# Graph network kernel on one Trainium2 core: the node MLP tiles are moved from phases of their own into the edge loops

### What does this kernel compute?

```python
h = relu(layernorm(x))
x = x + conv(h, src, dst)                    # scaled h[src] summed by dst
h = relu(layernorm(x))
n = _ln(_mlp(h, node_enc))                   # 64 wide
e = _ln(_mlp(edge_attr, edge_enc))
for s in range(2):
    ce = concatenate([e, n[src], n[dst]])
    e = e + _ln(_mlp(ce, edge_blk[s]))
    agg = segment_sum(e, dst)
    n = n + _ln(_mlp(concatenate([n, agg]), node_blk[s]))
out = x + _mlp(n, dec)
```

### What was edited?

The last 192 rounds of each loop are taken in 12 groups of 16, and in each group one node tile is worked on by pieces, one piece per round, on all three engines. A tile is 512 nodes from the lower half and 512 from 5,844 higher, so that a group of 16 rounds finishes the upper nodes of one tile. The thirteenth tile is worked on after the loop, by itself (`nodes_again`). In `edge_step`, TensorE's piece stands behind the sums, the turn and the second matmul of the older rounds, and ahead of the new round's first matmul; in `first_layer` it stands at the end of the round. One PSUM bank goes to the node tiles, so `hps` in `first_layer` and `tps` in `edge_step` have one bank in place of two. Each step has tables of its own, and the node state and x go through DRAM by transfers that ScalarE issues. In setup, a test is added to the one that chooses between 392 and 496 rounds: each chunk of 512 edges must have moved far enough in the node numbers; where it has not, 496 rounds are run and all 13 tiles come after the loop. In `first_layer` the bias rows of all six MLPs are prepared, in place of three.

The core of the diff:

```diff
-HALF = 6656
-NODES = 2 * HALF
+NODE_TILE = 512
+NT = 13
+UPPER = N_NODES - NT * NODE_TILE
+NODES = 2 * NT * NODE_TILE
 HI = NODES // P
-NT = HALF // 512
+LATE = 16
+BEHIND = 5
 PAD_NODE = N_NODES
 PAD_DST = 20000
...
+READY_ROUND = FAST_ROUNDS - LATE * (NT - 1) + BEHIND - 4
+READY_STEP = NODE_TILE // (2 * LATE)
+READY_LESS = 2 * READY_STEP * READY_ROUND - (UPPER + NODE_TILE)
+NO_CHUNK = 20000
...
+def rounds_and_nodes(eng, body, count_sb, first=1):
+    quads = load_count(eng, count_sb, "quads")
+    early = quads - (NT - 1) * LATE // QUAD
+    for m in range(first):
+        for b in range(QUAD):
+            body(Slot(m, b))
+    with eng.Fori(first, early) as m:
+        for b in range(QUAD):
+            body(Slot(m, b))
+    with eng.Fori(0, NT - 1) as j:
+        for i in range(LATE):
+            body(Slot(j * (LATE // QUAD) + early + i // QUAD, i % QUAD), i, j)
+    return Slot(quads, 0)
+def nodes_again(eng, body, count_sb):
+    again = load_count(eng, count_sb, "again")
+    start = eng.value_load(count_sb[0:1, 4:5], min_val=0, max_val=NT - 1)
+    with eng.Fori(start, NT) as j:
+        body(j + again, j)
+    return again + NT
...
-        ps_d = dram("sender_part", (NODES, D))
-        pr_d = dram("receiver_part", (NODES, D))
+        ps_d = [dram(f"sender_part{s}", (LAST_BASE + WIN, D)) for s in range(STEPS)]
+        pr_d = [dram(f"receiver_part{s}", (LAST_BASE + WIN, D)) for s in range(STEPS)]
+        node_d = [dram(f"node_state{s}", (NT, P, NODE_TILE)) for s in range(STEPS)]
+        x2_d = dram("node_x", (NT, P, 2 * TILES * X_DIM))
...
+                    step(v.tensor_tensor(need[:, :], need[:, :], first_f[:, :], ALU.subtract))
+                    step(v.scalar_tensor_tensor(high[:, :], need[:, :], float(WIN), high[:, :], ALU.mult, ALU.max))
...
+                    step(v.tensor_scalar(count_f[:, 4:5], count_f[:, 3:4], -1.0, float(NT - 1), ALU.mult, ALU.add))
...
+    def act_part(self, act, j):
+        r = slice(XROW, XROW + XG) if self.first else slice(0, XROW + XG)
+        for q in range(2):
+            ins = self.nc.scalar.activation(self.buf["part"][r, q, :], self.agg[r, node_cols(j, q)], ACT.Copy)
+        ins.then_inc(self.part_ok, 1)
+    def act_silu(self, act, u):
+        wait_u(act, self.pre, u)
+        self.nc.scalar.activation(self.buf["h"][:, :], self.n_ps[:, :], ACT.Silu, bias=self.col("b0")).then_inc(self.h_ok, 1)
+    def pe_pre(self, pe, u):
+        b = self.buf
+        if self.first:
+            wait_u(pe, self.ht_ok, u)
+            self.nc.tensor.matmul(self.n_ps[:, :], self.w_in[:, :], b["ht"][:, :], start=True, stop=True).then_inc(self.pre, 1)
+            return
+        wait_u(pe, self.part_ok, u)
+        wait_u(pe, self.last_copied, u)
+        wait_u(pe, self.in_ok, u, 16 * self.n_in)
+        self.nc.tensor.matmul(self.n_ps[:, :], self.w_in[:, :], b["was"][:, :], start=True, stop=False)
+        for q in range(2):
+            ins = self.nc.tensor.matmul(self.n_ps[64 * q:64 * q + 64, :], self.w_agg[:, :], b["part"][0:XROW + XG, q, :],
+                                        start=False, stop=True)
+        ins.then_inc(self.pre, 1)
+    def pe_second(self, pe, u):
+        wait_u(pe, self.h_ok, u)
+        self.nc.tensor.matmul(self.n_ps[:, :], self.one_bf[:, :], self.b1, start=True, stop=False)
+        for i in range(TILES):
+            ins = self.nc.tensor.matmul(self.n_ps[:, P * i:P * i + P], self.buf["h"][:, P * i:P * i + P], self.w_mid[:, :],
+                                        start=False, stop=i == TILES - 1)
+        ins.then_inc(self.y_ok, 1)
+    def pe_turn(self, pe, u):
+        wait_u(pe, self.t_ok, u)
+        for i in range(TILES):
+            ins = self.nc.tensor.transpose(self.n_ps[:, P * i:P * i + P], self.buf["t"][:, i, :, :].rearrange("p q d -> p (q d)"),
+                                           self.ident[:, :])
+        ins.then_inc(self.turned, 1)
+    def pe_out(self, pe, u, q):
+        if q:
+            wait_u(pe, self.copied, u)
+        else:
+            wait_u(pe, self.new_ok, u)
+        r = slice(64 * q, 64 * q + 64)
+        for i in range(TILES):
+            ins = self.nc.tensor.matmul(self.n_ps[:, P * i:P * i + P], self.buf["new"][r, P * i:P * i + P], self.proj[r, :],
+                                        start=True, stop=True)
+        ins.then_inc(self.o_ok, 1)
+    def dve_squares(self, dve, u):
+        v, b = self.nc.vector, self.buf
+        wait_u(dve, self.y_ok, u)
+        y, y_sb = self.n_ps[:, :].rearrange("p (k d) -> p k d", d=D), b["t"][:, :, :, :].rearrange("p i q d -> p (i q) d")
+        v.tensor_copy(y_sb, y).then_inc(self.y_in, 1)
+        wait_u(dve, self.y_in, u)
+        v.tensor_tensor(b["sq"][:, :, :], y, y_sb, ALU.mult).then_inc(self.sq_ok, 1)
+        wait_u(dve, self.sq_ok, u)
+        v.tensor_reduce(b["red"][:, :], b["sq"][:, :, :], AX_X, ALU.add).then_inc(self.red_ok, 1)
+    def dve_scaled(self, dve, u):
+        v, b = self.nc.vector, self.buf
+        wait_u(dve, self.sd_ok, u)
+        v.reciprocal(b["rs"][:, :], b["sd"][:, :]).then_inc(self.r_ok, 1)
+        wait_u(dve, self.r_ok, u)
+        v.tensor_tensor(b["t"][:, :, :, :].rearrange("p i q d -> p (i q) d"), self.n_ps[:, :].rearrange("p (k d) -> p k d", d=D),
+                        b["rs"][:, :].rearrange("p (k d) -> p k d", d=1).broadcast_to([P, 8, D]), ALU.mult).then_inc(self.t_ok, 1)
+    def dve_new(self, dve, u):
+        v, b = self.nc.vector, self.buf
+        wait_u(dve, self.turned, u)
+        if not self.first:
+            dve.wait_ge(self.out_ok, u * (16 * self.n_out) + 16 * self.n_out)
+        ins = v.tensor_scalar(b["new"][:, :], self.n_ps[:, :], self.col("g"), self.col("beta"), ALU.mult, ALU.add)
+        if self.first:
+            ins.then_inc(self.new_ok, 1)
+            return
+        ins.then_inc(self.dstep, 1)
+        wait_u(dve, self.dstep, u)
+        v.tensor_tensor(b["new"][:, :], b["new"][:, :], b["was"][:, :], ALU.add).then_inc(self.new_ok, 1)
...
+    def pe_late(self, pe, i, j):
+        k = i - BEHIND
...
+        if k == 2:
+            self.pe_pre(pe, j)
+        elif k == 3:
+            self.pe_second(pe, j)
+        elif k == 5:
+            self.pe_turn(pe, j)
+        elif k in (6, 7):
+            if not self.dec:
+                self.pe_out(pe, j, k - 6)
+            elif k == 6:
+                self.pe_hidden(pe, j)
+            else:
+                self.pe_decode(pe, j)
...
-        h_ps, y_ps = ([ps(f"{k}{i}") for i in range(2)] for k in ("hps", "yps"))
+        h_ps, n_ps = ps("hps"), ps("nps")
+        y_ps = [ps(f"yps{i}") for i in range(2)]
...
+                    wait(pe, h_ok, n.back(1))
...
+                def body(n, i=None, j=None):
                     second(n.back(2))
                     encode(n.back(1))
                     turn_in(n)
                     sums(n.back(4))
                     turn(n.back(4))
+                    if i is not None:
+                        nodes.pe_late(pe, i, j)
 
...
-        h_ps, y_ps, t_ps = ([ps(f"{k}{i}") for i in range(2)] for k in ("hps", "yps", "tps"))
-        agg_ps, keys = ps("aggps"), ps("keys")
+        h_ps, y_ps = ([ps(f"{k}{i}") for i in range(2)] for k in ("hps", "yps"))
+        t_ps, agg_ps, keys, n_ps = ps("tps"), ps("aggps"), ps("keys"), ps("nps")
+        nodes = NodeTiles(sem=sem, n_ps=n_ps, more_ps=t_ps, **work)
...
-                    wait(pe, new_ok, n.back(2))
+                    wait(pe, new_ok, n.back(1))
...
+                def body(n, i=None, j=None):
                     sums(n.back(3))
                     turn(n.back(3))
                     second(n.back(1))
+                    if i is not None:
+                        nodes.pe_late(pe, i, j)
                     landed(pe, win_in, n, 32)
                     wait(pe, oha_ok, n)
...
 
-                def body(n):
+                def body(n, i=None, j=None):
                     scale(n.back(1))
-                    silu(n)
-
-                last = rounds(act, body, count_sb, 2)
+                    if i is not None:
+                        if i == BEHIND:
+                            wait(act, added, n.back(BEHIND))
+                        nodes.act_late(act, i, j)
+                    silu(n, i, j)
+                    if i is not None:
+                        nodes.act_late_dma(act, i, j)
+
+                nodes.act_begin(act)
+                last = rounds_and_nodes(act, body, count_sb, 2)
                 scale(last.back(1))
+                wait(act, added, last.back(1))
+                held(act, passed)
+                done = nodes_again(act, lambda u, j: nodes.act_whole(act, u, j), count_sb)
+                nodes.act_end(act, done)
+                held(act, passed)
 
...
-def node_phase(nc, agg, node, x1, vecs, mean_w, ident, eps_c, ps_d, pr_d, mlp, w_in, w_mid, proj, first=False, w_agg=None,
-               dec=None):
...
```

(109 more changed lines are left out.)

557 lines of the change are left out of this document (282 added, 275 removed).

### What does the profiler show before the change?

How to read it: one execution, slowest core, us unless ns; L and a number is a source line. 1 busy time by engine, 2 the same in 40 slices (tenths; PEclk the granted TensorE clock), 3 DMA queues, 4 the chain that set the end, 5 groups by cost and what they waited for, 6 DMA issues and landing times. The chain is left out here.

```text
span 12938.0 us, 199130 instructions
## 1 busy us (share of the span) xinstructions
PE 9012.2 (70%) x55238; PEld 7146.2 (55%) x55238; DVE 4987.8 (39%) x9971; ACT 5587.4 (43%) x8714; POOL 8938.0 (69%) x9514
## 2 busy tenths in 40 slices
PE   4577777777777776766767677676666666666667
PEld 4566666666666655555555555554444444444444
DVE  8833333333333334444444434433333333333332
ACT  0144444444444334444444444444444444444444
POOL 1177777777777627777777777755777777777772
PEclk8776766766667668888888888888888888888887
DMA  3122222222222223333333333332323233323221
GB/s 87 23 44 43 43 44 43 44 43 43 44 43 43 41 52 96 96 97 95 96 96 95 97 95 96 97 81 68 70 69 70 70 69 71 69 70 70 69 71 28
DMA packets 1494709, 868.26 MB, mean 67 GB/s; under 512 B 1034240, under 2 KB 1191713, under 8 KB 1494000
## 3 DMA queue, kind: packets, MB, share of 16 engines
q1 hardware_dynamic: 1189001, 588.32, 17.1%
q0 software_dynamic: 303840, 258.89, 12.0%
q10 hardware_dynamic: 1808, 20.32, 0.5%
HBM read 636.43 MB, written 246.07 MB: 68 GB/s over the span
## 5 line engine op out<-in xcount | busy, mean ns | idle before, releaser
L1261 POOL DMA_INDIRECT edge_blk_g<-sender_part,edge_blk_lst x6272 | 5917.8, 944 | 2327.4 <-issue 1910.8
L930 POOL DMA_INDIRECT fl_gx<-sender_x,fl_lst x3136 | 2959.1, 944 | 994.7 <-issue 946.8
L1312 PE MATMUL edge_blk_hps<-ident,edge_blk_g 128*128 128x128 f32 x6272 | 1218.6, 354 | 2546.8 <-DMA edge_blk_g<-sender_part,edge_blk_lst 2546.8
L1312 PEld LDWEIGHTS edge_blk_hps<-ident,edge_blk_g 128*128 128x128 f32 x6272 | 1023.6, 247 | 3197.2 <-DMA edge_blk_g<-sender_part,edge_blk_lst 3197.2
L1327 ACT ACT_TABLE_LOAD x1568 | 2011.7, 1283 | 51.2 <-PEq L73 23.9
L1387 DVE SCALAR_TENSOR_TENSOR agg<-edge_blk_aggps,vecs,agg 64x64 f32 x1568 | 433.5, 276 | 3584.6 <-PE edge_blk_aggps L1277 3457.7
L1342 ACT ACTIVATE edge_blk_h<-edge_blk_hps,vecs 128x512 f32<-128x512 f32 x784 | 538.6, 687 | 2675.7 <-PE edge_blk_hps L1312 2675.7
L1277 PE MATMUL edge_blk_aggps<-edge_blk_ohb,edge_blk_t 128*64 128x64 f32 x12544 | 1330.4, 287 | 6.3 <-DVE agg L1387 6.3
L1277 PEld LDWEIGHTS edge_blk_aggps<-edge_blk_ohb,edge_blk_t 128*64 128x64 f32 x12544 | 1199.4, 196 | 145.9 <-issue 104.3
L1297 PEld LDWEIGHTS edge_blk_yps<-w_edge_blk,edge_blk_h 128*128 128x128 f32 x6272 | 1028.2, 232 | 56.7
L1018 ACT ACT_TABLE_LOAD x784 | 1005.9, 1283 | 29.4 <-PEq L73 15.7
(11 more groups left out here) (268 smaller groups left out, 11697.6 us busy)
## 6 DMA issues: line engine op xcount, KB each, us to landing
edge_blk_e<-edge_state SPq DMA_DIRECT2D x784, 256.0 KB, 2.8
edge_state<-fl_e SPq DMA_DIRECT2D x392, 256.0 KB
edge_blk_g<-sender_part,edge_blk_lst POOLq DMA_INDIRECT x6272
edge_blk_dlb<-local_dst SPq DMA_DIRECT2D x1568, 64.0 KB
edge_state<-edge_blk_new SPq DMA_DIRECT2D x392, 256.0 KB, 3.1
fl_gx<-sender_x,fl_lst POOLq DMA_INDIRECT x3136
edge_blk_win<-receiver_part SPq DMA_DIRECT2D x1568, 16.0 KB
fl_attr<-attr_slots SPq DMA_DIRECT2D x392, 32.0 KB
```

What stands on the lines that cost most here:

```text
L930: pool.indirect_dma_start(out=gx[n.b][:, j % TILES, j // TILES, D:], out_offset=None, in_=xg_d, in_offset=bass.IndirectOffsetOnAxis(ap=lst ...
L1261: pool.indirect_dma_start(out=g[n.b][:, i, 64 * c:64 * c + 64], out_offset=None, in_=ps_d, in_offset=bass.IndirectOffsetOnAxis(ap=lst[n.b] ...
L1312: ins = nc.tensor.matmul(h_ps[n.half][:, P * i:P * i + P], g[n.b][:, i, :], ident[:, :], start=False, stop=i == TILES - 1)
```

### How fast was the old version?

| what | value |
|---|---|
| time, median of 3 (lowest, highest) | 12941.45 us (12936.62, 12944.91) |
| profiled execution: its own time, and its span | 12939.84 us, 12938.0 us |
| busy: TensorE, VectorE, ScalarE, GpSimd | 9012.2, 4987.8, 5587.4, 8938.0 us |
| granted TensorE clock, mean | 0.785 |
| TensorE busy from 12760 to 12938 us (the last node phase, 13 tiles), clock 0.63 | 150.69 us |
| gathers in one loop | 3,136 |
| start to start of two gathers within a loop (first loop at 1500 us, second at 5500 us) | 1.25 us |

### What did the forecast say?

GpSimd's gathers were taken to bound all three loops. Gaps of 619 us shrink to 67 + 58 + 53 = 178 us, saving about 440 us, less 5 to 10 us setup and 10 us first layer: 12515 us, range 12455 to 12610.

### Faster or slower?

Faster: a run takes 3.5% less time than it did.

The kernel after took 12486.78 us (median of 8 runs, 12482.81 to 12489.92), against 12943.65 us for the kernel before (8 runs, 12936.62 to 12952.36): ratio 0.9647, 95% interval 0.9636 to 0.9658, faster by 457 us.

What follows compares the result with a forecast made beforehand.

Steps and rivals of the forecast that it cites:

- The gathers set the pace of the loops, with the node tiles in them as without: All three loops: GpSimd sets the pace, 944 ns a gather and 0.30 us between, eight making a round of about 10 us.
- The gain is what leaves the stretches between the loops in which nothing is gathered: After each loop: 619 us without gathers in all, which twelve of thirteen tiles leave, saving about 440 us.
- What stays in each stretch, for the drain of the last rounds, one tile alone and the way on, is 67, 58 and 53 us: After each loop: 19 us drain, a 29 us tile (38 for the encoder's), about 10 us barrier and loads; 178 us together.
- The first layer is tighter and may pay 10 us, at most 80: Loop one: moved tile work has less TensorE idle time, 35 us over 16 rounds; 10 us allowed, up to 80 in the range.
- 5 to 10 us of growth in setup: Setup, before the first gather: it grows by 5 to 10 us.
- A round that gets 2 to 4 us more of TensorE's work borrows from the four buffers: Rounds holding tile pieces: 2 to 4 us of added TensorE work fits beside the gathers by borrowing from the four buffers.
- 11.6 us of TensorE a tile: Tile work moved into the loops: 150.69/13 = 11.6 us of TensorE a tile, spread over 16 rounds.
- The added test in setup could send the kernel down the long path: Setup: if edge order fails the test, 104 more rounds a loop and 39 lone tiles, about 16400 us; slower overall given 0.05.

### Why was the prediction right?

12515 us was said (12455 to 12610), 12487 us was measured: 457 us of gain where 426 were expected, and the mechanism was the one forecast.

*The gathers set the pace of the loops, with the node tiles in them as without.* Right. Leaving one gather in eight out of the kernel after took 1470 us off, the full 1.25 us for each, and the tiles' own presence cost the loops 8 us: with the 36 tiles left out of the loops altogether, the kernel took 12516 us, of which 38 us is a fill of the node tables that only this variant needed in setup.

*The gain is what leaves the stretches between the loops in which nothing is gathered.* Right, and this is the main cause of the outcome: those stretches went from 619 us to 152 us, 466.5 us less, while everything else grew by 17 us. With the same tile code but all tiles worked on behind the loops, the kernel took 13440 us, slower than before by 503 us: the code itself is dearer than the old phases, because a tile alone is a chain of 23 to 31 us, where the three old phases began one every 12, 9 and 13 us (starts of ScalarE's silu, in the trace of the kernel before) behind one preparation for all tiles. It pays only because 36 of the 39 tiles are hidden.

*What stays in each stretch, for the drain of the last rounds, one tile alone and the way on, is 67, 58 and 53 us.* Right in kind, somewhat too large: 51.7, 54.4 and 46.1 us were measured, 26 us less in all, nearly the whole 28 us between 12515 and 12487. The stretch that was most off is the first, by 15 us. The drain behind loop one is 11 us, not 19, the 19 having been read behind an edge step; the encoder's tile alone took 31 us where 38 was said, and the way to the next loop 8 us and not 10. The tile behind loop two took 25 us and the decoder's 23 us where 29 was said for each.

*The first layer is tighter and may pay 10 us, at most 80.* It paid less than the others. Loop one is 5.8 us longer than before, but 4 to 5 us of that are there with no tile in it, in the first 12 rounds; its 12 tiles cost 1 us, where those of loops two and three cost 4 and 3 us. 5 to 10 us of growth in setup was also said; the first gather came at 553.3 to 560.2 us in the kernels that kept the setup, against 556.5 us before, so no growth can be told from these single traces.

*A round that gets 2 to 4 us more of TensorE's work borrows from the four buffers.* In effect right: the loops kept GpSimd's pace. The work itself was put at 11.6 us of TensorE a tile, read from the last old phase at a granted clock of 0.63. That is too high for the edge steps: in their rounds, at 0.86 and 0.85, a tile took 6.4 and 7.3 us. In the first layer it took 11.9 us, at a clock of 0.70, so there the figure was right by luck. All of it is less than the 35 and 51 us that TensorE waits over 16 rounds, so the error had no effect on the time. Moving TensorE's piece to the very front of each round did not slow the kernel (12481.6 us, ratio 0.9649 with an interval of 0.9633 to 0.9666), so the place that the change gives it in an edge step, behind the older rounds' work, is not what makes it fit.

*The added test in setup could send the kernel down the long path.* It did not: 3,136 gathers a loop, as before.

### What carries over to other kernels?

When one engine's queue sets the pace of a loop and nothing of that engine runs in the phases between, count that engine's idle stretches first: they are the price of the phases, whatever the other engines do in them. Work that is cut into pieces, one a round, each using what an earlier round left, is then nearly free as long as the other engines have more waiting in the rounds than the pieces take (here 35 to 51 us over 16 rounds, against 6 to 12 us of TensorE a tile), even when it costs more on its own than the pipelined phase did. What remains is drain, one unpipelined piece and the start of the next loop, and those are best read from a first tile or last round in the trace, loop by loop, since they differ.

### What did the runs show of the hardware?

Most gathers that began while VectorE was adding two operands that both lie in the on-chip memory took longer. The add that finishes a node tile (`n_new<-n_new,n_was`) is such an operation. The kernel after's timeline in loop two, at two tiles:

```profile
7298.91 0.94 POOL L1739 DMA_INDIRECT edge_blk_g<-sender_part,edge_blk_lst  x1 [0.30 <-issue]
...
7299.00 0.69 DVE L1160 TENSOR_TENSOR n_new<-n_new,n_was 128x512 f32<-128x512 f32 x1
...
8420.38 0.94 POOL L1739 DMA_INDIRECT edge_blk_g<-sender_part,edge_blk_lst  x1 [0.30 <-issue]
...
8421.55 0.69 DVE L1160 TENSOR_TENSOR n_new<-n_new,n_was 128x512 f32<-128x512 f32 x1
8421.63 1.42 POOL L1739 DMA_INDIRECT edge_blk_g<-sender_part,edge_blk_lst  x1 [0.30 <-issue]
...
8423.36 0.94 POOL L1739 DMA_INDIRECT edge_blk_g<-sender_part,edge_blk_lst  x1 [0.30 <-issue]
```

At the second tile the gather began 0.08 us into the add and took 1.42 us, ending 0.8 us after the add. In loops two and three of the kernel after, all 13 gathers longer than 1 us (1.08 to 1.42 us) began during one of the 24 adds, and each ended 0.8 us after it. Four more began during an add and kept their 0.94 to 0.95 us: one 0.04 us after the add's start (there the add took 0.76 us in place of 0.69), and three in its last 0.1 us. A gather that had begun before the add, as at the first tile, also kept its 0.94 to 0.95 us. In the two kernels whose loops hold no tile work, no gather of loops two and three is longer than 1 us; no run took the add alone away, so that it is the add, and not something that comes with it, is argued and not shown. The 13 gathers took 3.6 us more than 13 others; they are nearly half of the 7.9 us by which the gathers of these loops grew, and the rest is spread over many gathers and not explained.

The Trainium skill's page "SBUF — State Buffer", section "SBUF: two separate sides", says that VectorE and GpSimd share a pair of ports by an exclusive lock, that a VectorE operation with two SBUF inputs takes part in it only against a GpSimd operation that reads SBUF, and that whichever starts first has it for its whole instruction while the other is blocked. These rows agree in one direction only: 16 adds began while a gather was running, 0.09 to 0.89 us after its start, and each took its usual 0.69 us and began within 0.04 us of the end of VectorE's operation before it, so a running gather did not hold the add up.

TensorE's clock falls when a tile is worked on alone. Windows of the kernel after: the three lone tiles, and a stretch of loop three ahead of its tiles (columns: window, length, busy time and count of TensorE, its weight loads, VectorE, ScalarE and GpSimd, granted clock, DMA share, GB/s).

```profile
4512.00:4545.00 33.00, 14.16 (x57) 10.07 (x53) 9.65 (x22) 5.20 (x8) 0.00 (x0) 0.55 0.14 35
8492.00:8518.00 26.00, 11.56 (x35) 7.00 (x35) 5.91 (x10) 4.70 (x6) 0.00 (x0) 0.50 0.15 40
12462.00:12486.00 24.00, 11.11 (x37) 5.74 (x37) 5.11 (x10) 7.95 (x9) 0.00 (x0) 0.57 0.07 16
8900.00:8950.00 50.00, 33.40 (x191) 25.07 (x190) 17.04 (x37) 22.89 (x36) 37.81 (x41) 0.84 0.29 70
```

In a lone tile TensorE waits for another engine before nearly every step, and the granted clock is 0.50 to 0.57, that is at or near the lower of its two levels, 1.2 GHz; in loop three it is 0.84, mostly the upper one, 2.4 GHz. In the rounds that hold tiles it is 0.86 and 0.85 in loops two and three, but 0.70 in loop one. The two matmuls of 512 columns on `n_was` took 2.07 us together in the lone tile and a mean of 594 ns each in loop two's rounds; a whole tile of loop two took TensorE 11.6 us alone and 6.4 us in the rounds, one of the encoder 14.2 and 11.9 us. So the same tile code is cheaper for TensorE in the loops than alone.
